# Reordering the late part of a graph-and-experts kernel: products of the last expert groups, their list and the end rows

### What is the reference?

```python
x = x + gnn(layernorm(x), adj)            # 128 graphs of 128 nodes, D = 128
# expert part, on all 16384 rows; 32 experts, hidden size 32:
y = layernorm(x)
idx = argmax(y @ router_w.T + router_b)   # one expert per row
h = relu(y @ W1[idx] + b1[idx])
x = x + relu(h @ W2[idx] + b2[idx])
```

### What does the change do?

In the late part, four orders are changed. TensorE's hidden product of a group follows in the round of its turning, and its results one round later instead of two; ScalarE and VectorE are put in the same order, and the loops have one round less. The results product reads the experts' numbers into registers before it waits for its operands. The second list is made ahead of the last quad's logits, and turned in another bank with another wait. The end rows are split 16 and 16 between SyncE and ScalarE, and ScalarE issues its share in three portions of 3, 7 and 6. GpSimd scatters the second late group ahead of a small normalization.

```diff
-SP_ENDS, SOME_ENDS = 18, (3, 3, 4, 4)
+SP_ENDS, SOME_ENDS = 16, (3, 7, 6)
...
 # GpSimd
             scatter_results(late(0))
+            scatter_results(late(1))
             end_norm(last_quad)
-            for m in range(1, LATE):
+            for m in range(2, LATE):
                 scatter_results(late(m))
...
 # ScalarE
             turn_rows(late(1), turn_bank[late(1).par])
+            hidden(late(0), hid_bank[late(0).par])
+            hidden(late(1), hid_bank[late(1).par])
             some_ends(1)
-            hidden(late(0), hid_bank[late(0).par])
+            turn_rows(late(2), turn_bank[late(2).par])
             some_ends(2)
-            turn_rows(late(2), turn_bank[late(2).par])
-            hidden(late(1), hid_bank[late(1).par])
-            some_ends(3)
             hidden(late(2), hid_bank[late(2).par])
...
-            for m in range(EARLY, LATE + 1):
-                if m < LATE:
-                    turn_rows(late(m), turn_bank[late(m).par])
-                if m > EARLY:
-                    hidden(late(m - 1), hid_bank[late(m - 1).par])
+            for m in range(EARLY, LATE):
+                turn_rows(late(m), turn_bank[late(m).par])
+                hidden(late(m), hid_bank[late(m).par])
...
 # VectorE
             results(late(0), out_bank[late(0).par], True)
+            list_tiles(LISTED, True)
+            results(late(1), out_bank[late(1).par], True)
             sum_logits(last_quad)
-            list_tiles(LISTED, True)
+            keep_list(2, bank[3], EARLY, LISTED)
             row_stats(last_quad)
-            results(late(1), out_bank[late(1).par], True)
-            keep_list(2, bank[1], EARLY, LISTED)
             results(late(2), out_bank[late(2).par], True)
             prepare(late(EARLY), True)
-            for m in range(EARLY, LATE + 2):
+            for m in range(EARLY, LATE + 1):
                 if m + 1 < LATE:
                     prepare(late(m + 1), True)
-                if m >= EARLY + 2:
-                    results(late(m - 2), out_bank[late(m - 2).par], True)
+                if m > EARLY:
+                    results(late(m - 1), out_bank[late(m - 1).par], True)
...
 # TensorE
             def results(n, dst, late):
                 p = n.par
+                pass_pick(pe, n, late, pe_passed)
+                experts = load_experts(pe, pe_regs, n, late)
                 wait_quad(pe, t_out_ok, n + (-2))
                 wait_quad(pe, t_hid_ok, n)
-                pass_pick(pe, n, late, pe_passed)
-                experts = load_experts(pe, pe_regs, n, late)
...
                 if step == 0:
-                    wait_quad(pe, x2_ok, last_quad)
+                    pe.wait_ge(list_known, 2)
...
-                    pe.wait_ge(list_known, 2)
+                    wait_quad(pe, lg_sum, last_quad)
...
             hidden(late(0), hid_bank[late(0).par])
+            hidden(late(1), hid_bank[late(1).par])
             turn_close(last_quad)
...
             results(late(0), out_bank[late(0).par], True)
+            turn_rows(late(2), turn_bank[late(2).par])
+            results(late(1), out_bank[late(1).par], True)
             score(last_quad)
-            turn_rows(late(2), turn_bank[late(2).par])
-            hidden(late(1), hid_bank[late(1).par])
-            results(late(1), out_bank[late(1).par], True)
             hidden(late(2), hid_bank[late(2).par])
-            wait_quad(pe, lg_sum, last_quad)
-            turn_list(2, bank[1])
+            wait_quad(pe, x2_ok, last_quad)
+            turn_list(2, bank[3])
             results(late(2), out_bank[late(2).par], True)
-            for m in range(EARLY, LATE + 2):
+            for m in range(EARLY, LATE + 1):
                 if m < LATE:
                     turn_rows(late(m), turn_bank[late(m).par])
-                if EARLY < m <= LATE:
-                    hidden(late(m - 1), hid_bank[late(m - 1).par])
-                if m >= EARLY + 2:
-                    results(late(m - 2), out_bank[late(m - 2).par], True)
+                if m > EARLY:
+                    results(late(m - 1), out_bank[late(m - 1).par], True)
+                if m < LATE:
+                    hidden(late(m), hid_bank[late(m).par])
```

### What did one profiled run look like?

One profiled execution on the slowest core, in us unless ns is written; L12 is line 12 of the kernel. 1 busy time (PEld: TensorE's weight loads), 2 busy tenths in 40 slices (PEclk: granted clock), 3 DMA queues, 4 the chain that ended last, 5 costly groups with the idle time before them and its releaser, 6 DMA issues.

```text
span 986.1 us, 19992 instructions
## 1 busy us (share of the span) xinstructions
PE 904.3 (92%) x6067; PEld 790.8 (80%) x6067; DVE 687.8 (70%) x2243; ACT 464.9 (47%) x906; POOL 633.0 (64%) x706
## 2 busy tenths in 40 slices
PE   3899999999999999999999999999999999669980
PEld 3788888888888888888888888888888888447760
DVE  6266777777777887777777777777787777757430
ACT  3344444444444455555555555555555554224430
POOL 5545555555555556667777777667777775636774
PEclk9899999999999999999999999999999999756975
DMA  4104111111110111111111111111111111533310
GB/s 130 41 23 76 33 33 34 33 32 32 32 33 23 34 53 33 42 50 55 52 51 48 54 54 54 54 54 54 54 54 48 39 33 44 151 93 89 94 57 0
DMA packets 80443, 50.64 MB, mean 51 GB/s; under 512 B 15553, under 2 KB 76215, under 8 KB 80259
## 3 DMA queue, kind: packets, MB, share of 16 engines
q1 hardware_dynamic: 61714, 31.20, 12.0%
q0 software_dynamic: 9344, 16.69, 5.0%
q10 hardware_dynamic: 9330, 2.09, 1.3%
HBM read 30.92 MB, written 21.10 MB: 53 GB/s over the span
## 4 chain that ended last, share of the span: by engine, by line
PE 37%; POOL 21%; issue 18%; DVE 12%; ACT 7%; DMA 1%; ACTq 1%; SPq 1%; DVEq 0%; POOLq 0%
PE psum L1383 9%; PE psum L1385 8%; PE psum L1384 8%; PE psum L1393 4%; POOL sorted_rows L602 4%; DVE work L1293 4%; POOL out L621 4%; POOL h_lo L661 3%; POOL work L666 3%; PE psum L1423 2%; PE psum L1412 2%; PE psum L1481 2%; POOL xn L537 2%; POOL rstd L534 2%; POOL att L673 2%
## 5 line engine op out<-in xcount | busy, mean ns | idle before, releaser
L1383 PE MATMUL psum<-h_hi,wt_hi 128*128 128x256 f32 x832 | 248.6, 299 | 0.0
L1385 PE MATMUL psum<-h_hi,wt_lo 128*128 128x256 f32 x832 | 238.1, 286 | 0.0
L1384 PE MATMUL psum<-h_lo,wt_hi 128*128 128x256 f32 x832 | 237.7, 286 | 0.0
L621 POOL DMA_INDIRECT out<-t_out,ids x156 | 158.2, 1014 | 68.7 <-issue 50.6
L1383 PEld LDWEIGHTS psum<-h_hi,wt_hi 128*128 128x128 f32 x832 | 157.6, 189 | 6.1 <-issue 3.8
L1385 PEld LDWEIGHTS psum<-h_hi,wt_lo 128*128 128x128 f32 x832 | 157.4, 189 | 0.0
L1384 PEld LDWEIGHTS psum<-h_lo,wt_hi 128*128 128x128 f32 x832 | 157.2, 189 | 0.0
L602 POOL DMA_INDIRECT sorted_rows<-row,slot x124 | 124.3, 1002 | 39.0 <-issue 35.3
L656 POOL TENSOR_TENSOR h_lo<-h,h_hi 128x256 fp32r<-128x256 f32 x32 | 23.4, 732 | 148.9 <-ACT h_hi L819 148.9
L1383 PE MATMUL psum<-xnT_hi,wt_hi 128*128 128x512 f32 (+1 forms) x160 | 68.2, 426 | 5.2 <-POOL xnT_lo L648 2.8
L740 ACT ACTIVATE t_hid<-psum,t_w 32x128 f32<-32x128 f32 x156 | 43.3, 347 | 57.8 <-PE psum L1412 54.5
(11 more groups left out here) (237 smaller groups left out, 2295.3 us busy)
## 6 DMA issues: line engine op xcount, KB each, us to landing
rows_in<-sorted_rows SPq DMA_DIRECT2D x156, 66.0 KB, 2.0
x_nat<-in_x SPq DMA_DIRECT2D x32, 256.0 KB, 3.1
adj_nat<-in_adj SPq DMA_DIRECT2D x32, 256.0 KB, 2.9
out<-t_out,ids POOLq DMA_INDIRECT x156
sorted_rows<-row,slot POOLq DMA_INDIRECT x124, 2.3
sorted_rows<-fill_row SPq DMA_DIRECT2D x18, 66.0 KB
work<-in_L_gnn_conv_w SPq DMA_DIRECT2D x1, 1088.0 KB
sorted_rows<-fill_row ACTq DMA_DIRECT2D x15, 66.0 KB, 1.6
```

Source lines behind the costliest of these rows:

```text
L621: pool.indirect_dma_start(out=out_rows[:, :], out_offset=bass.IndirectOffsetOnAxis(ap=ids[:, n.par, t:t + 1].bitcast(u32), axis=0), in_=t_ ...
L1383: pe.matmul(dst, wh, hi, start=start, stop=False)
L1384: pe.matmul(dst, wh, lo, start=False, stop=False)
L1385: return pe.matmul(dst, wl, hi, start=False, stop=stop)
```

### How fast was the old version?

| what | value |
|---|---|
| time, median of 3 runs | 986.54 us (985.1 to 988.43) |
| the profiled execution: its own time, span | 987.89 us, 986.1 us |
| PE, DVE, ACT, POOL busy | 92%, 70%, 47%, 64% of the span |
| PE busy in the last six of 40 slices, tenths | 6 6 9 9 8 0 |

### Did it help?

The edit saved 0.73% of the run time.

With the change the kernel takes 979.08 us (median of 5 runs, 976.72 to 980.99); the kernel before takes 986.16 us (5 runs, 984.77 to 988.43). The ratio is 0.9927, 95% interval 0.9908 to 0.9947: faster by 0.7%, or 7.1 us. The forecast was 980 us, in a range from 976.5 to 984.

The account below looks back on a forecast made before the run. The prediction took GpSimd's row of 68 scatters to set the end. A list 3.6 us sooner and rounds about 5 us sooner gave 8 to 9 us, less 2 us lost, net about 6.5: 980 us, range 976.5 to 984.

Parts of the forecast that it names:

- That GpSimd sets the end: Late part: 68 result scatters on GpSimd at 1.29 us each, hardly a gap, then a 9.4 us tail, set the end.
- That the new rounds save about 5 us between load and scatter: Second list's groups on TensorE: group three's hidden product and results follow one round sooner, about 5 us.
- That the row loads start some 3.6 us sooner: Second list: hidden product ahead of the closing turn, end rows out of ScalarE's way; list and row loads 3.6 us sooner.
- That about 2 us are lost: Late rounds: VectorE's other work and small gaps until TensorE's clock rises take 2 us off the 8 to 9 us.
- The forecast's strongest case for slower: Late rounds: each waits for ScalarE, 0.7 us over 17 rounds, 12 us, ending near 991 us; chance of slower 0.06.

### Why was the prediction right, and where a step missed?

The time and the direction were right: 980 us forecast, 979.08 measured, against 986.16 before. The main cause is the order of rounds in the last 17 groups of tiles; the second is that TensorE reads the experts' numbers ahead of its waits. TensorE runs a group's hidden product in the round of its turning and its results one round later instead of two, and the first scatter of these groups follows the first row load by 14.46 us instead of 19.34. With only that order put back in the changed kernel the distance was 19.54 us and the time 983.87 us; with only that order in the old kernel it was 14.32 us and the time 983.08 us. So of the 7.1 us gained, that order makes 4.8 us where the rest is changed too, and 3.0 us by itself.

- **That GpSimd sets the end: held.** The forecast took the end as the first scatter of the second list plus a solid row of 68 scatters plus a tail. After the change the row took 88.72 us against 87.88, and the tail behind the last scatter was 9.4 us in both. This is why a few microseconds ahead of that row are worth as much in the total. The Trainium skill, "DMA: Bandwidth & Descriptors", section "Issuing engine by pattern", names GpSimd as the issuing engine for indirect transfers, and in this kernel all of them stand on it. The Trainium skill's section "Latency and other measured facts" on the same page puts the first byte of a transfer that GpSimd issues at about 1 us and calls that the overhead of emission. One scatter held GpSimd for 0.97 us here, which is near it, and 0.30 us passed until the next; the first byte itself stands in no row here.
- **That the new rounds save about 5 us between load and scatter: held,** 4.88 us measured.
- **That the row loads start some 3.6 us sooner: the size held (4.04 us), the reason did not, so the size is partly luck.** The forecast credited moving the second group's hidden product ahead of the closing turn and taking end rows out of ScalarE's way, and counted the register read as a remaining cost of about a microsecond. It took the 2.02 us ahead of the second group's results for a wait for the activation, but the profile's row names the engine's own issue, and the activation had ended at 862.49 us, 0.88 us before that product began at 863.37. With the experts' numbers read ahead of the waits and nothing else changed, two results products on the way to the list waited 2.0 us instead of 4.1, and the loads began 13.49 us after the last quad's closing addition (the mark on VectorE that all these kernels share) instead of 16.78; with the new rounds added, 12.52 us, as early as with the whole change (12.74). So the reordering is not needed for the sooner loads. The shorter waits are 2.1 of the 3.3 us; the other 1.2 us went with a higher granted clock, and whether that came from the early read is open. With the whole change the list was known 6.9 us sooner, 2.7 us of it by faster products at a higher granted clock, but the loads then waited 3.0 us for end rows to land, which the forecast did not see. With the old order around the list, and the rounds and the read changed, the kernel took 980.29 us. What the reordering and the new split add is 1.2 us by the medians, 2.2 us by the ratios (0.9949 and 0.9927), and the intervals of the ratios overlap, so it is not told apart from nothing.
- **That about 2 us are lost: mis-sized, and taken from no row.** GpSimd's solid row of 68 scatters grew by 0.84 us. The activation now stands inside TensorE's round, as the forecast said, but only 0.34 us of it shows ahead of a results product. By its measured parts (4.04 + 4.88 - 0.84) the profiled pair gained 8.1 us from the mark on; 1.18 us of that is missing from the spans, because the later execution reached the mark later, and 1.01 us of this was there when the first list's row loads began. That the total came out so near the forecast is partly luck too.
- **The forecast's strongest case for slower,** 0.7 us lost to ScalarE in each of 17 rounds, did not come. At the lower clock a round of TensorE took 887.92 - 882.62 = 5.30 us against 4.89 before and 5.1 for GpSimd's four scatters, so TensorE could fall behind by 0.2 us a round, and only while the clock was low. From about 904 to 941 us a round took 4.2 to 4.7 us.

Whether the parts simply add is not shown. By the medians the new rounds alone gave 986.1 - 983.08 = 3.0 us, the early read alone 1.4 us (its interval, ratio 0.9971 to 1.0005, reaches no change), both together 5.8 us; by the ratios it is 3.4, 1.2 and 5.0 us, and each is uncertain by more than a microsecond. The traces show one way in which they help each other: with the read behind the waits a round of TensorE at the lower clock took 5.97 us instead of 5.30, the new rounds left GpSimd's row of scatters with gaps, and it took 89.88 us, with the read ahead 88.31. But the clock also stayed low for longer in the first of these two executions.

Still open is what the kernel would gain if the end rows did not hold the loads. Moving four of them from ScalarE to SyncE gave 978.62 us, no difference that can be told, because SyncE then issued its own end rows until 862.7 us and the loads began no sooner.

### What carries over to other kernels?

When one engine runs a solid row of work to the end, count from the start of that row: every microsecond ahead of it is a microsecond of the total, and the depth of a pipeline costs most when it is filled. When a stage is moved closer to its producer, look at what sits between the wait and its work (here a read of registers) and move it ahead of the wait. When an event is made sooner, read which other wait takes its place; here a list known 6.9 us sooner brought the loads only 4 us.

### What did the runs show of the hardware?

The granted clock of TensorE in the same stretch differed between executions of like work. In the kernel before with only the experts' numbers read ahead of the waits, and in the same kernel with the new rounds added (which changes nothing in this stretch), the windows 851 to 858 and 858 to 864 us were (window, its length, busy time and count of PE, PEld, DVE, ACT and POOL, granted clock, DMA share, GB/s), first the one and then the other:

```profile
851.00:858.00 7.00, 6.10 (x32) 4.74 (x32) 5.39 (x24) 1.80 (x6) 5.14 (x6) 0.70 0.65 188
858.00:864.00 6.00, 4.22 (x17) 3.10 (x17) 3.30 (x19) 1.80 (x8) 4.17 (x5) 0.50 0.50 146
```

```profile
851.00:858.00 7.00, 6.83 (x31) 5.66 (x30) 4.74 (x20) 1.22 (x4) 4.84 (x5) 0.50 0.62 177
858.00:864.00 6.00, 3.52 (x22) 2.37 (x20) 4.02 (x22) 2.84 (x9) 4.00 (x5) 0.78 0.46 134
```

A share between 0.50 and 1.00 is a stretch in which the clock changed between its two levels, 1.2 and 2.4 GHz. Two results products stand on the way to the list. The first took 1.15 us in the one execution and 2.06 us in the other, the second 2.07 and 1.15 us. All of TensorE's products between the closing addition and the list together took 0.45 us less in the other, so of the 0.97 us by which its row loads began sooner about half is a matter of when the clock changes. In the second execution the rise came after TensorE had been busy for 6.83 of 7.00 us.

The order around the list went with the clock as well. In the four kernels where the hidden products of the first two late groups run together ahead of the closing addition, the window from 851 to 858 us was granted 0.89, 0.92, 0.97 and 0.98; in the four others 0.50, 0.50, 0.56 and 0.70, in one execution of each. The row loads gained nothing by it, as they then waited for end rows.

The Trainium skill, "TensorE: Matmul & The Clock Gate", Part 1, says that activity releases the throttled clock and that the moment of it varies from run to run; both agree with these rows.
